# Head weights as 8 rows in a first small transfer; the third subtraction and the context products in other places

## The chip, the cores and the metric

The kernel runs on all 8 cores of one Trainium2 chip. Each core takes one batch element and does the whole network on it; the cores exchange nothing. The metric is the device time in microseconds (us) of the slowest core.

## The reference, cut

Four layers, each added to the stream `x` (128 tokens x 128 channels per core) behind a LayerNorm; the context `ctx` has 120 rows.

```python
x = x + xattn0(ctx, ctx, layernorm(x))     # 16 heads of 8; per head v,k,q = head @ Wv.T, Wk.T, Wq.T (8x8, the same for all heads)
                                           # softmax over the 120 keys, then @ Wo.T + bo
x = x + moe(layernorm(x))                  # 16 routed experts, top 4, and 2 shared, gelu
x = x + xattn1(layernorm(x), ctx, mask)    # Q = query @ Wq + bq, K = ctx @ Wk + bk, V = ctx @ Wv + bv, masked softmax, @ Wo + bo
q, k, v = three fast feed-forward trees of layernorm(x)   # 4 levels choose one of 16 leaves
x = x + softmax(q k^T / sqrt(128)) v
```

## The kernel before

All operands are fp32 unless said. Every engine has its own program, written out by hand in the order in which it runs; semaphores join them. TensorE (PE) runs nearly without a hole over the span, so its order decides where each product stands.

**Loads.** SP issues `pk` (packk: the context transposed and a group pattern) and `x_sb` (L214, L215), then waits for `px` and `pk` (L216, L217) before it issues `pb`, `pc` and the large ones (L218 to L227). ScalarE issues `px` (packx: x transposed, Wq and Wk of a head repeated over 128 rows, the bias; L317). Only these two queues carry loads.

**Front of layer 0.** Four products on zeros, 512 columns wide (`warm`, L566, L618), start TensorE. `wqrow` (L413) is a VectorE copy that repeats the 8 columns of Wq for 16 heads; L620 multiplies it with Wk over 128 equal groups of rows, and `blocks`, filled with 1/16 on the diagonal blocks (L244), cuts the head blocks out into `bd` (L416). XC0 (L623) is x centred and transposed, copied by ScalarE to `xcT0` (L319); XQ (L627) = `bd` x `xcT0`. VectorE runs LayerNorm's bn_stats, bn_aggr and eps (L418 to L422) and then pads the context (L424), POOL takes the power -1/2 (L268), and the transpose L571 spreads the result (`spread`, L631). Between these steps stand eight, eight and three narrow `warm` products (128 columns; L624, L628, L632). Then `scores` (L576, untransposed, only for the maximum) and `scoresT` (L583, transposed, from the normed queries).

**Softmax.** VectorE finds the negated maxima of group j (L431, four groups of four heads); `less_max(j)` (L590) subtracts them inside PSUM by a product; ScalarE takes the exponential of group j (L327) into `probT`; `denominators(j)` sums it over the keys with ones (L598, eight narrow tiled products), `values(j)` does the same with the context values into bank O. Order on TensorE (L637 to L660): scoresT, less_max 0, 5 warm, less_max 1, 3 warm, denominators 0, eps and stream products (L646, L647), less_max 2, Wo x Wv (L650), less_max 3, denominators 1 and 2, its centring (L655), the transposed stream (L656), denominators 3, values 0 to 3.

**Output of layer 0.** VectorE takes the reciprocal of the denominators (L439) and makes `onT` (L442). TensorE meanwhile does Wq x centring (L663, "AQ", copied to `aqc` by ScalarE, L332) and 3 warm, then waits for `onT` and does the output products L666 and L667. Behind these stand the products of the second attention that need only the context: `pc` x `pk` for K and V (L669, read by ScalarE into `kT1` and `vT1`, L342), the router product (L672), the first expert products (L680), the spread of the next LayerNorm, and `aqc` x `kT1` and bias x `kT1` (L689, L690), read by ScalarE into `aK` and `cB` (L348, L349), which POOL masks (L298 to L301).

**POOL.** It splits the leaf biases in three parts (L279 to L289), makes the mask terms (L291, L292), and only then `rstd_of(1)` (L293), the LayerNorm power of layer 1.

PSUM has eight banks; `DEN, O, CVO_P, CTXP` are banks 4 to 7 and held the scores before.

## Time and profile before

| | before |
|---|---|
| median of 3 runs | 46.19 us (46.09 to 46.52) |
| the profiled execution | 46.5 us, span 44.8 us on its slowest core |
| spans of cores 0 to 7 | 43.0, 44.8, 43.2, 44.7, 44.4, 43.7, 43.5, 44.4 us |
| PE busy, weight loads busy | 87%, 71% of the span |
| DVE, ACT, POOL busy | 52%, 41%, 43% |
| granted clock, mean per core | 0.987 to 1.000 |

The span runs from the first to the last instruction of a core; what lies around it adds 1.7 us in the profiled execution. PE is TensorE's products, PEld its weight loads, DVE VectorE, ACT ScalarE, POOL GpSimd, SP the engine that only issues transfers; "SPq" and "ACTq" are the queues. A chain of work is the sequence that ended last, followed back from the last instruction: at each step to what released it.

### The profile page before, as it was taken

Reading aid. Unit: us, or ns where it says so; the run is one execution under the profiler, and the core shown is the slowest. Engines: PE = TensorE matmul, PEld = TensorE weight load, DVE = VectorE, ACT = ScalarE, POOL = GpSimd, SP = SyncE. Lnnn points to the kernel's source line nnn. Section 1 sums busy time; section 2 is a strip of 40 time slices with the busy share of each in tenths; the row PEclk is TensorE's granted clock in tenths of the full one; section 3 lists DMA queues with packets and bytes.
Section 4 is the critical chain, followed back from the end, with each engine's and each line's share of the span. In section 5 each row is a group of like instructions: output and inputs, shape, how many; then the busy total and the mean of one; then the engine's idle time right before and its main releaser. Section 6 shows DMA issues by size and latency. Waiting matters only on the chain.

```text
span 44.8 us, 983 instructions; the slowest of 8 cores (43.0 to 44.8 us)
## 1 busy us (share of the span) xinstructions
PE 38.9 (87%) x359; PEld 31.7 (71%) x359; DVE 23.5 (52%) x70; ACT 18.5 (41%) x55; POOL 19.1 (43%) x42
## 2 busy tenths in 40 slices
PE   1956999999999999999997987999999999999400
PEld 1206997558696868989992736489799999996200
DVE  1913842039702572596928341917899694941020
ACT  0920222000929925769966222000361999105200
POOL 3782097199899801329200920080018099300000
PEclk9999999999999999999999999999999999999996
DMA  0262899989469999999520000000000000000001
GB/s 0 50 126 26 209 241 242 298 251 310 107 178 377 362 340 322 340 384 340 220 81 0 0 7 0 0 0 0 0 7 0 0 0 0 0 0 0 15 3 55
DMA packets 2012, 5.48 MB, mean 122 GB/s; under 512 B 599, under 2 KB 1367, under 8 KB 1751
## 3 DMA queue, kind: packets, MB, share of 16 engines
q1 hardware_dynamic: 1863, 5.34, 39.5%
q10 hardware_dynamic: 144, 0.07, 0.6%
q8 instruction: 3, 0.05, 0.4%
q14 instruction: 2, 0.02, 0.1%
HBM read 5.35 MB, written 0.07 MB: 121 GB/s over the span
## 4 chain that ended last, share of the span: by engine, by line
PE 77%; DVE 6%; DMA 5%; issue 2%; ACT 2%; POOL 1%; DVEq 0%
PE bank L747 13%; PE bank L775 12%; PE bank L566 6%; DMA px<-in_packx 5%; PE bank L680 5%; PE bank L598 5%; PE bank L576 4%; PE bank L709 4%; PE bank L590 2%; PE bank L583 2%; PE bank L620 2%; PE bank L571 1%; POOL rstd L237 1%; DVE wqrow L413 1%; PE bank L627 1%
## 5 line engine op out<-in xcount | busy, mean ns | idle before, releaser
L566 PE MATMUL bank<-zero 128*128 128x128 f16 (+1 forms) x37 | 6.8, 325 | 1.0 <-DVE zero L406 1.0
L313 POOL TENSOR_TENSOR hid<-biased,taken 128x512 f32<-128x512 f32 x3 | 3.9, 1295 | 4.3 <-ACT biased L383 4.3
L237 POOL TENSOR_TENSOR rstd<-ve,minushalf 128x1 f32<-128x1 f32 x3 | 1.7, 568 | 8.5 <-DVE ve L512 3.3
L566 PEld LDWEIGHTS bank<-zero 128*128 128x128 f16 x37 | 3.9, 131 | 1.7 <-DVE zero L406 1.0
L383 ACT ACTIVATE biased<-bank,pc 128x128 f32<-128x128 f32 x8 | 2.3, 368 | 6.2 <-PE bank L747 6.2
L327 ACT ACTIVATE probT<-bank 120x512 f32<-120x512 f32 x4 | 2.2, 597 | 5.1 <-PE bank L590 5.1
L747 PE MATMUL bank<-x3nT,w_sb 128*128 128x128 f32 x32 | 4.2, 280 | 0.0
L747 PEld LDWEIGHTS bank<-x3nT,w_sb 128*128 128x128 f32 x32 | 3.8, 192 | 0.1
L775 PE MATMUL bank<-hid,w_sb 128*128 128x128 f32 x32 | 3.8, 277 | 0.0
L775 PEld LDWEIGHTS bank<-hid,w_sb 128*128 128x128 f32 x32 | 3.7, 192 | 0.0
L431 DVE TENSOR_REDUCE negmax<-bank 128x4 bf16<-128x480 f32 x4 | 2.4, 650 | 1.9 <-PE bank L576 1.9
L383 ACT ACTIVATE biased<-scaled,pc 128x128 f32<-128x128 f32 x8 | 2.4, 406 | 0.0
L775 PE MATMUL bank<-w_sb,hid 128*128 128x128 f32 x16 | 2.3, 276 | 0.0
L541 DVE SCALAR_TENSOR_TENSOR hid<-biased,taken 128x512 f32<-128x512 f32 x2 | 2.2, 1092 | 0.1
L747 PE MATMUL bank<-x3cT,w_sb 128*128 128x128 f32 x16 | 2.2, 281 | 0.0
L747 PEld LDWEIGHTS bank<-x3cT,w_sb 128*128 128x128 f32 x16 | 2.0, 194 | 0.2 <-issue 0.2
L709 PE MATMUL bank<-down_sb,gated 128*128 128x128 f32 x16 | 2.1, 281 | 0.0
L775 PEld LDWEIGHTS bank<-w_sb,hid 128*128 128x128 f32 x16 | 2.0, 191 | 0.0
L583 PEld LDWEIGHTS bank<-xqn,ctxpad 32*120 32x120 f32 x32 | 1.4, 223 | 0.9 <-issue 0.9
L576 PE MATMUL bank<-ctxpad,xq 32*128 32x480 f32 x8 | 2.0, 1083 | 0.0
L680 PE MATMUL bank<-x1nT,up_sb 128*128 128x128 f32 x14 | 1.9, 282 | 0.0
L709 PEld LDWEIGHTS bank<-down_sb,gated 128*128 128x128 f32 x16 | 1.9, 191 | 0.0
(210 smaller groups left out, 86.7 us busy)
## 6 DMA issues: line engine op xcount, KB each, us to landing
w_sb<-in_w SPq DMA_DIRECT2D x2, 1536.0 KB, 14.2
up_sb<-in_up SPq DMA_DIRECT2D x1, 576.0 KB, 6.3
down_sb<-in_down SPq DMA_DIRECT2D x1, 576.0 KB, 8.3
pc<-in_packc SPq DMA_DIRECT2D x1, 301.5 KB, 4.0
pb<-in_packb SPq DMA_DIRECT2D x1, 193.0 KB, 3.1
leafb_sb<-in_leafb SPq DMA_DIRECT2D x1, 192.0 KB, 4.6
half_sb<-in_half SPq DMA_DIRECT2D x1, 96.0 KB, 8.2
px<-in_packx ACTq DMA_DIRECT2D x1, 72.5 KB, 2.4
```

The costliest lines, as they stand in the source:

```text
L313: pool.tensor_tensor(hid[:, 4 * g:4 * g + 4, :], biased[:, 4 * g:4 * g + 4, :], taken_of(g), ALU.mult).then_inc(s_hp, 1)
L327: act.activation(probT[:, j, :], SCT[j][0:S2, :], ACT.Exp, scale=SCALE).then_inc(s_p, 1)
L383: last = act.activation(biased[:, k, :], src, ACT.Relu, bias=pc[:, C_B1 + k:C_B1 + k + 1])
L431: dve.tensor_reduce(negmax[:, j, :], SC[j][:, 0:PER * S2].rearrange("t (p k) -> t p k", k=S2), AX.X, ALU.max, negate=True).then_inc(s_nm, 1)
L566: pe.matmul(where[:, 0:cols], zero[:, :].broadcast_to([128, 128]), zero[:, :].broadcast_to([128, cols]), start=True, stop=True, skip_group ...
L576: pe.matmul(SC[j][:, 0:PER * S2], xq[32 * j:32 * j + 32, :], ctxpad[32 * j:32 * j + 32, :, :].rearrange("d p k -> d (p k)"), start=True, s ...
L583: pe.matmul(SCT[j][0:S2, p * T:(p + 1) * T], ctxpad[32 * j:32 * j + 32, p, :], xqn[32 * j:32 * j + 32, :], start=(p == 0), stop=False, til ...
L598: last = pe.matmul(dst[32 * p:32 * p + 32, 0:T], pad[:, at:at + 32], probT[:, j, p * T:(p + 1) * T], start=(j == 0), stop=(j == GROUPS - 1 ...
L680: last = pe.matmul(UP[i][:, (c - c0) * T:(c - c0 + 1) * T], up0_sb[:, c * 128:(c + 1) * 128], src[:, :], start=True, stop=True)
L709: last = pe.matmul(Y1[:, 0:D], gated[:, c, :], down0_sb[:, c, :], start=(i == 0 and c == c0), stop=(c == GATED - 1), skip_group_check=True)
L747: last = pe.matmul(fup(g)[:, i * T:(i + 1) * T], w1_sb[:, c * 128:(c + 1) * 128], src[:, :], start=True, stop=True)
L775: return pe.matmul(FACC[net][:, 0:128], *((w, act) if net < 2 else (act, w)), start=start, stop=stop)
```

## The change

The head weights leave packx and come as an array of their own, `headw`, 8 rows of 136 numbers (Wq repeated 16 times, Wk once), in the first transfer of SP's queue; the VectorE copy goes, the fold product contracts over 8 rows, and `blocks` holds ones. `pk` is issued by ScalarE behind `px`. The narrow warm products become 5, 5, 2, 2 and none instead of 8, 8, 3, 5 and 3, and the last 3 go. The third subtraction, and with it Wo x Wv, AQ and the K product of the context, stand ahead of the first denominators, in bank 5 (`EARLY`), copied out by VectorE; the centring of Wo x Wv stands between denominators 1 and 2; the two products with `kT1` stand between the values and the output product; the V product stays behind it; the second half of an expert product moves behind the spread. On POOL `rstd_of(1)` comes ahead of the mask terms and of the last leaf addition.

```diff
@@ SP
-            sp.dma_start(pk[:, :], packk).then_inc(s_pk, 16)
+            sp.dma_start(heads[:, :], headw).then_inc(s_wh, 16)
             sp.dma_start(x_sb[:, :], x).then_inc(s_x, 16)
@@ POOL
-            pool.memset(blocks[:, :, :], 1.0 / HEADS).then_inc(s_bm0, 1)
+            pool.memset(blocks[:, :, :], 1.0).then_inc(s_bm0, 1)
...
-            pool.wait_ge(s_leaf, 5)
-            pool.tensor_tensor(lpart[2][:, :, :], lres0[:, :, :], lres[:, :, :], ALU.add).then_inc(s_leaf, 1)
+            rstd_of(1)
             pool.wait_ge(s_mask, 16)
             pool.tensor_scalar(mscale[:, :], mask_sb[:, :], SCALE, None, ALU.mult).then_inc(s_mk, 1)
             pool.tensor_scalar(mneg[:, :], mask_sb[:, :], -NEG, NEG, ALU.mult, ALU.add).then_inc(s_mk, 1)
-            rstd_of(1)
...
             pool.tensor_tensor(cmask[:, :], cmask0[:, :], mneg[:, :], ALU.add).then_inc(s_mk, 1)
+            pool.wait_ge(s_leaf, 5)
+            pool.tensor_tensor(lpart[2][:, :, :], lres0[:, :, :], lres[:, :, :], ALU.add).then_inc(s_leaf, 1)
@@ ScalarE
             act.dma_start(px[:, :], packx).then_inc(s_px, 16)
+            act.dma_start(pk[:, :], packk).then_inc(s_pk, 16)
...
-            act.wait_ge(s_aqp, 1)
-            act.activation(aqc[:, :], CVO_P[:, 256:256 + D], ACT.Copy).then_inc(s_cpr, 1)
...
-            for i, dst, kw in ((0, kT1, {"bias": pc[:, C_BK:C_BK + 1]}), (1, vT1, {"bias": pc[:, C_BV:C_BV + 1]})):
-                act.wait_ge(s_cp, 2)
-                act.activation(dst[:, :], CTXP[:, i * 128:i * 128 + S2], ACT.Identity, **kw).then_inc(s_cpr, 1)
+            act.wait_ge(s_cp, 4)
+            act.activation(aK[:, :], CTXP[:, 0:S2], ACT.Copy).then_inc(s_cpr, 1)
+            act.activation(cB[:, :], CTXP[:, 128:128 + S2], ACT.Copy).then_inc(s_cpr, 1)
+            act.activation(vT1[:, :], CTXP[:, 256:256 + S2], ACT.Identity, bias=pc[:, C_BV:C_BV + 1]).then_inc(s_cpr, 1)
             act.wait_ge(s_lsh, 1)
             act.activation(ltanh[:, :], lshift[:, :], ACT.Tanh, scale=0.5).then_inc(s_tanh, 1)
             act.wait_ge(s_xn, 1)
             act.activation(rb1[:, :], RB1[:, 0:T], ACT.Copy).then_inc(s_rb1, 1)
-            act.wait_ge(s_cp, 4)
-            act.activation(aK[:, :], CTXP[:, 0:S2], ACT.Copy).then_inc(s_cpr, 1)
-            act.activation(cB[:, :], CTXP[:, 128:128 + S2], ACT.Copy).then_inc(s_cpr, 1)
@@ VectorE
-            dve.wait_ge(s_px, 16)
-            dve.tensor_copy(wqrow[:, :, :], px[:, None, X_WQ:X_WQ + HD].broadcast_to([128, HEADS, HD])).then_inc(s_wq, 1)
...
             dve.wait_ge(s_cvop, 1)
-            dve.tensor_copy(cvoT[:, :], CVO_P[:, 0:D]).then_inc(s_cvoT, 1)
+            dve.wait_ge(s_aqp, 1)
+            dve.wait_ge(s_cp, 1)
+            dve.tensor_copy(cvoT[:, :], EARLY[:, 128:128 + D]).then_inc(s_cvoT, 1)
+            dve.tensor_copy(aqc[:, :], EARLY[:, 256:256 + D]).then_inc(s_cpr, 1)
+            dve.tensor_scalar(kT1[:, :], EARLY[:, 384:384 + S2], pc[:, C_BK:C_BK + 1], None, ALU.add).then_inc(s_cpr, 1)
@@ TensorE
-            pe.wait_ge(s_wq, 1)
-            pe.matmul(FOLD[:, 0:D], wqrow[:, :, :].rearrange("p h e -> p (h e)"),
-                      px[:, None, X_WK:X_WK + HD].broadcast_to([128, HEADS, HD]), start=True, stop=True).then_inc(s_fold, 1)
+            pe.wait_ge(s_wh, 16)
+            pe.matmul(FOLD[:, 0:D], heads[:, 0:D], heads[:, None, D:D + HD].broadcast_to([HD, HEADS, HD]), start=True, stop=True
+                      ).then_inc(s_fold, 1)
             pe.wait_ge(s_cen, 2)
+            pe.wait_ge(s_px, 16)
...
-            warm(8, cols=128)
+            warm(5, cols=128)
...
-            warm(8, cols=128)
+            warm(5, cols=128)
...
-            warm(3, cols=128)
+            warm(2, cols=128)
...
             less_max(0)
-            warm(5, DEN, 128)
+            warm(2, DEN, 128)
             less_max(1)
-            warm(3, DEN, 128)
+            pe.wait_ge(s_pb, 16)
+            pe.matmul(EARLY[:, 128:128 + D], pb[:, B_WO:B_WO + 128], pb[:, B_WV:B_WV + 128], start=True, stop=True).then_inc(s_cvop, 1)
+            pe.wait_ge(s_pc, 16)
+            pe.matmul(EARLY[:, 256:256 + D], pc[:, C_AQ:C_AQ + 128], cen[:, 0:D], start=True, stop=True).then_inc(s_aqp, 1)
+            pe.matmul(EARLY[:, 384:384 + S2], pc[:, C_AK:C_AK + 128], pk[:, CX_T:CX_T + S2], start=True, stop=True).then_inc(s_cp, 1)
+            less_max(2)
             denominators(0)
...
-            less_max(2)
-            pe.wait_ge(s_pb, 16)
-            pe.matmul(CVO_P[:, 0:D], pb[:, B_WO:B_WO + 128], pb[:, B_WV:B_WV + 128], start=True, stop=True).then_inc(s_cvop, 1)
             less_max(3)
             denominators(1)
+            pe.wait_ge(s_cvoT, 1)
+            pe.matmul(CVO_P[:, 0:DM], cvoT[:, :], cen[:, :], start=True, stop=True).then_inc(s_cvop, 1)
             denominators(2)
-            pe.wait_ge(s_cvoT, 1)
-            pe.matmul(CVO_P[:, 128:128 + DM], cvoT[:, :], cen[:, :], start=True, stop=True).then_inc(s_cvop, 1)
...
+            pe.matmul(CTXP[:, 0:S2], aqc[:, :], kT1[:, :], start=True, stop=True).then_inc(s_cp, 1)
+            pe.matmul(CTXP[:, 128:128 + S2], pc[:, C_BQ:C_BQ + 1].broadcast_to([128, 128]), kT1[:, :], start=True, stop=True).then_inc(s_cp, 1)
             pe.wait_ge(s_cvoc, 1)
-            pe.wait_ge(s_pc, 16)
-            pe.matmul(CVO_P[:, 256:256 + D], pc[:, C_AQ:C_AQ + 128], cen[:, 0:D], start=True, stop=True).then_inc(s_aqp, 1)
-            warm(3, WARM0, 128)
             pe.wait_ge(s_onT, 1)
...
-            for i, w in ((0, C_AK), (1, C_AV)):
-                pe.matmul(CTXP[:, i * 128:i * 128 + S2], pc[:, w:w + 128], pk[:, CX_T:CX_T + S2], start=True, stop=True
-                          ).then_inc(s_cp, 1)
+            pe.matmul(CTXP[:, 256:256 + S2], pc[:, C_AV:C_AV + 128], pk[:, CX_T:CX_T + S2], start=True, stop=True).then_inc(s_cp, 1)
...
-            moe_up(RAW, xcT[1]).then_inc(s_mraw, 1)
+            pe.matmul(UP[RAW][:, 0:T], up0_sb[:, 0:128], xcT[1][:, :], start=True, stop=True)
             pe.wait_ge(s_r, 1)
             spread(RB1, 1).then_inc(s_rb, 1)
-            pe.wait_ge(s_cpr, 3)
-            pe.matmul(CTXP[:, 0:S2], aqc[:, :], kT1[:, :], start=True, stop=True).then_inc(s_cp, 1)
-            pe.matmul(CTXP[:, 128:128 + S2], pc[:, C_BQ:C_BQ + 1].broadcast_to([128, 128]), kT1[:, :], start=True, stop=True
-                      ).then_inc(s_cp, 1)
+            pe.matmul(UP[RAW][:, T:2 * T], up0_sb[:, 128:256], xcT[1][:, :], start=True, stop=True).then_inc(s_mraw, 1)
             pe.wait_ge(s_xn, 1)
```

## Rows read from the trace of the kernel before

**Rows 1.** The head of the page: the slowest core's span.

```profile
span 44.8 us, 983 instructions; the slowest of 8 cores (43.0 to 44.8 us)
```

**Rows 2.** Chain of work, slowest core (1): start us, us, what.

```profile
0.80 2.38 DMA px<-in_packx
...
3.78 0.80 PE bank L620 x2
4.57 0.43 PE bank L623 x2
5.00 0.85 PE bank L566 x8
5.85 0.53 PE bank L627 x2
...
7.24 0.21 PE bank L571
...
7.77 1.92 PE bank L576 x8
9.69 1.01 PE bank L583 x32
10.70 0.36 PE bank L590 x4
11.06 0.29 PE bank L566 x5
...
11.74 0.43 PE bank L598 x8
...
13.62 0.61 PE bank L598 x16
14.23 0.42 PE bank L655 x2
14.65 0.22 PE bank L656 x2
...
16.71 0.49 PE bank L666 x2
...
42.42 0.35 DVE out_sb L559
```

**Rows 3.** The same chain on the fastest core (0).

```profile
7.04 1.02 PE bank L576 x8
8.05 0.87 PE bank L583 x32
8.93 0.36 PE bank L590 x4
...
40.67 0.35 DVE out_sb L559
```

**Rows 4.** Timeline of core 1: start us, us, engine, line, operation, operands.

```profile
0.98 1.89 PE L566 MATMUL bank<-zero 128*128 128x512 f16 x4 [0.98 <-DVE zero L406]
...
4.82 0.28 DVE L418 BATCH_NORM_STATS2 stats<-x_sb 128x6 f32<-128x128 f32 x1
...
5.04 0.28 ACT L319 ACTIVATE xcT<-bank 128x128 f32<-128x128 f32 x1 [2.53 <-PE bank L623]
...
5.66 0.83 POOL L268 TENSOR_TENSOR rstd<-ve,minushalf 128x1 f32<-128x1 f32 x1 [2.02 <-DVE ve L422]
...
13.66 1.00 POOL L289 TENSOR_TENSOR lpart<-lres 128x384 bf16<-128x384 f32 x1
...
15.30 0.96 DVE L439 RECIPROCAL rden<-bank 128x128 f32<-128x128 f32 x1 [0.32 <-PE bank L598]
```

**Rows 5.** Transfers of core 1: tile, queue, operation, count, KB, us from issue to landing.

```profile
pc<-in_packc SPq DMA_DIRECT2D x1, 301.5 KB, 4.0
...
x_sb<-in_x SPq DMA_DIRECT2D x1, 64.0 KB, 3.1
out<-out_sb SPq DMA_DIRECT2D x1, 64.0 KB, 1.6
```

More of the change, by code:

```diff
@@ L43 @@
 GONE = -3e38
[L46 removed]
+X_T, X_BO, X_END = 0, 128, 129
 CX_T, CX_G, CX_END = 0, 120, 124
@@ L56, with build @@
 H_END = NETS * 128
-def build(nc: bass.Bass, x, packx, packk, packb, packc, half, mask, maskT, up0, down0, w1, w2, leafb, out):
+def build(nc: bass.Bass, x, headw, packx, packk, packb, packc, half, mask, maskT, up0, down0, w1, w2, leafb, out):
     stack = ExitStack()
@@ L138, in build @@
         x3full, out_sb = sb("x3full", [T, D]), sb("out_sb", [T, D])
-        s_x, s_px, s_pk, s_half, s_pb, s_pc, s_mask = (
-            sem(n + "_loaded") for n in ("x", "packx", "packk", "half", "packb", "packc", "mask"))
+        s_x, s_wh, s_px, s_pk, s_half, s_pb, s_pc, s_mask = (
+            sem(n + "_loaded") for n in ("x", "head_weights", "packx", "packk", "half", "packb", "packc", "mask"))
         s_up0, s_down0, s_w1, s_w2, s_leafb = (sem(n + "_loaded") for n in ("up0", "down0", "w1", "w2", "leafb"))
@@ L863, in _layout @@
     shared = {
-        "half": half, "packc": packc,
+        "headw": np.concatenate([np.tile(f["L0_xattn_Wq"], (1, HEADS)), f["L0_xattn_Wk"]], axis=1), "half": half, "packc": packc,
         "up0": np.concatenate([up, up_shared], axis=1), "down0": np.concatenate([down, down_shared], axis=1),
@@ L882, in _layout @@
     return cores
-ORDER = ("x", "packx", "packk", "packb", "packc", "half", "mask", "maskT", "up0", "down0", "w1", "w2", "leafb")
+ORDER = ("x", "headw", "packx", "packk", "packb", "packc", "half", "mask", "maskT", "up0", "down0", "w1", "w2", "leafb")
 def kernel(**inputs):
```

16 lines of the change are left out of this document (9 added, 7 removed).

## The prediction

> **What bounds the kernel now.** I read the page's head first, then the chain of work of the slowest core, the same chain of the fastest, and only then timelines of the two stretches that the change touches. The page's head [rows 1] shows that the eight cores, which run the same program on data of the same size, lie 1.8 us apart, and the metric is the slowest. The chains say where this comes from. On core 1 the score product L576 takes 1.92 us and the transposed scores L583 1.01 us [rows 2]; on core 0 they take 1.02 us and 0.87 us [rows 3]. From the first subtraction L590 to the last vector instruction the cores agree: 42.42 - 10.70 = 31.72 us on core 1, 40.67 - 8.93 = 31.74 us on core 0. So everything behind L590 is common to all, and the slow core is slow ahead of it, where TensorE is still at the lower of its two clocks (1.2 GHz instead of 2.4). L583 at the high clock is 0.87 us, and core 1 needs 0.14 us more; work at half rate for 0.28 us gives just that, so core 1's clock rises at about 9.69 + 0.28 = 9.97 us.
>
> What had the engine done before? It starts with four warm-up products at 0.98 us [rows 4], whose chain ends by 2.87, then has nothing until L620 at 3.78 us [rows 2], because L620 waits for the packx transfer (landed at 3.18 us) and for a copy of it on VectorE. From 3.78 us on it is fed without a hole. The rise on core 1 comes 9.97 - 3.78 = 6.2 us after the start of that unbroken stretch. The clock that the page prints does not show this ramp, so the rate must be read from durations.
>
> After L590 the chain is nearly all TensorE in program order, with one VectorE wait inside it: the reciprocal L439 (0.96 us) starts at 15.30 us, when the last denominator product is done [rows 4], and L666 at 16.71 us [rows 2] waits for the product made with it.
>
> **The change, part by part.**
>
> *Head weights.* The small transfer goes first on SP's queue at 0.80 us, and L620's product waits for it alone. No row shows an 8-row load. The nearest are the output store, 64 KB with 1.6 us to landing [rows 5], and packx, 72.5 KB with 2.38 us [rows 2]. So it lands between 2.4 and 3.18 us. The warm-up products release the engine a little before 2.87 us [rows 4]. I take 2.75 us for the fold product, near the store, since 4 KB is smaller still; the other end is 3.2 us. The VectorE copy between packx and the fold is gone with it.
>
> The Trainium skill (DMA: Bandwidth & Descriptors, Rules for kernel authors) says that under 64 KB a transfer is mostly overhead, which speaks against an early landing. By it the small load would land with packx, and the sum below would be up to 0.45 us worse. No row of this kernel decides it: 64 KB take 1.6 us in one place and 3.1 in another [rows 5].
>
> *Front chain.* Centred input (XC0): the fold keeps 0.6 us of the engine (its 0.80 us chain less the fill that the next one overlaps) and packx, now first in its queue, has landed: 3.35 us, against 4.37 us now (chain entries such as L623's 4.57 [rows 2] stand 0.2 us behind an engine's start). Its copy on ACT starts 0.67 us behind it, at 5.04 us today, and takes 0.28 us [rows 4], so XQ starts 1.1 us behind XC0, at 4.45 us. Five warm-ups instead of eight save 3 x 0.106 us (0.85 us for 8 [rows 2]), but here the copy ends last and the saving is only 0.2 us. Behind XQ (0.53 us [rows 2]) five warm-ups of 0.106 let the spread L571 go 1.07 us later, at 5.5 us. The second path to it is LayerNorm: bn_stats 4.82, POOL's rstd from 5.66 for 0.83 us [rows 4], 1.7 us in all from bn_stats. It starts 1.04 us behind the fold, thus at 3.8 us, if x has landed: rstd at 5.5 us too. The x load shows 3.1 us from its issue [rows 5], which comes some 0.4 us behind the first at 0.80; that would be 4.35 us, and with this bound the spread is at 6.1 us. I take 5.6 us against 7.03 us now (7.24 in the chain [rows 2]). The scores start 0.5 us later, at 6.1 us instead of 7.7 (7.77 in the chain).
>
> *The clock.* Now the unbroken feeding would begin at 0.98 us instead of 3.78, if the hole closes. With the same 6.2 us the latest core rises at 7.2 us. The score product has run cold for 1.1 us by then, half rate, leaving 0.47 us; with 0.87 us for L583, L590 starts at 8.55 us. Small holes stay (0.1 us ahead of the fold, 0.15 ahead of XQ, 0.1 ahead of the spread), so I take 8.7 us against 10.70: -2.0 us. If the rise does not move at all (9.97 us), the front is still 1.4 us earlier, but L583 and what follows run cold: L590 at about 9.7, -1.0 us.
>
> *Between the first subtraction and the reciprocal.* Warm-ups go from 5 + 3 to 2: six at the high clock are 6 x 0.057 = 0.34 us (0.29 us for five [rows 2]) saved. Two fp32 products come in, AQ and AK, at 0.22 us each as L656: +0.44 us. The third, WO x WV, and the third subtraction only move. The first denominators need only the first exponential, which ends earlier. The denominators of groups 1 and 2, a run of 16 that took 0.61 us, are split by the centring product L655, and the product L656 (0.22 us) now follows a tiled run. A run of 8 alone is 0.43 us, and a full product behind a tiled one 0.42 us [rows 2]. So 0.61 + 0.42 + 0.22 = 1.25 us becomes 0.43 + 0.42 + 0.43 + 0.42 = 1.70 us: +0.45 at most; chain ends overlap, and I take +0.35 (lower end 0.1). Together +0.45 us.
>
> The Trainium skill (TensorEngine Tiling (Array Packing), Key Properties) has it that a change of tiling mode drains TensorE. The 0.42 against 0.22 us of the rows agrees. If the drain cost nothing the split would be free.
>
> *Around the output product.* The two context products move behind the values, 0.44 us, where AQ and three warm-ups were; the reciprocal covers both. L666 stays 1.4 us behind the reciprocal's start. Cover gone, it would cost 0.4 us. VectorE takes three copies of about 0.29 us well ahead of the reciprocal; ScalarE loses one.
>
> *Behind it.* One context product instead of two stands ahead of the router product, and two fewer behind the spread of the next LayerNorm, 0.22 us each as L656. But VectorE and ScalarE work between these steps (the copy that the router waits for, the shift of the logits) stays as it is and soon decides: of the 0.66 us I count 0.15, with 0 and 0.4 as ends.
>
> *POOL and queues.* The 1.00 us addition at 13.66 [rows 4] and the two mask steps move behind the rstd step, which now comes some 1.5 us earlier. They fall into POOL's later idle time and cost nothing; left ahead of it they would hold the rstd step up by part of that 1.00 us. The vpad copy keeps its place. packk now goes second on ACT's queue, so SP, which waits for it, issues packb and all behind it 0.1 to 0.3 us later. packc (4.0 us to landing [rows 5], issued some 0.4 us behind packx's landing) lands near 7.9 us and is wanted behind two subtractions, two warm-ups and Wo x Wv, near 9.7 us.
>
> **Sum.** Front and clock -2.0, middle +0.45, behind -0.15: -1.7 us on a span of 44.8 us [rows 1], 43.1 us. The profiled execution took 46.5 us, 0.3 above the median of the runs shown (46.19), which makes the middling rise before a little earlier than the profiled one, so against the median I count 1.5 us: 44.7 us.
>
> **Rivals.**
> 1. *The clock rises earlier* (forecast): 44.7 us, 44.2 to 45.1. For it: the two chains, the hole at 2.87 to 3.78. Chance 0.55.
> 2. *The holes that stay are enough to keep the rise late*, or the small load lands with packx: fold at 3.2, rise near 9.5, L590 at 9.7. -1.0 + 0.45 - 0.15 = -0.7 us, 45.5 us (45.1 to 45.7). For it: I have no row for a stretch with such holes. Chance 0.25.
> 3. *x decides*: it lands at 4.35 us, the spread waits for LayerNorm until 6.1 us with TensorE idle for 0.6 us, the rise stays near 9.9. L590 at 10.1: -0.6 + 0.3 = -0.3 us, 45.9 us, within 1%. Against it: x now stands behind 4 KB in its queue and no longer behind packk. Chance 0.12.
> 4. *Slower*: that same idle stretch, where three warm-ups fewer stand, delays the rise beyond 10.7 us. Everything to it runs at half rate, so L590's work ends no earlier than today, and the middle's +0.3 us stands alone, with up to 0.3 us for products run cold: 46.6 to 46.9, taken as 46.8 us. It decides once the hole ahead of L571 exceeds about 0.5 us. Chance 0.08.
>
> **How the numbers follow.** About 1% is what a measurement of this kernel can tell from no change. Faster by over 1% (below 45.73 us) holds rivals 1 and 2: 0.80. Same: 0.12. Slower: 0.08. The range 44.2 to 45.9 us leaves out little of 1, the top of 3, and all of 4; the forecast's own range is 44.2 to 45.1.
>
> **What would show it.** Fold product at 2.7 to 2.8 us; no TensorE hole from 0.98 us; XC0 at 3.35, the spread at 5.6, scores at 6.1 us; L583's counterpart 0.87 us on all cores; cores less than 1.2 us apart; the first subtraction of the slowest core before 8.9 us; from there to the last vector instruction 0.3 us longer than 31.7. Wrong would be a spread of cores as today, a fold near 3.2 us, or idle time at the spread.

## The result and the profile after

| | before | after |
|---|---|---|
| median of all executions | 46.15 us (45.85 to 48.01, 20 runs) | 46.86 us (46.06 to 47.77, 20 runs) |
| ratio after to before | | 1.008, 95% interval 1.004 to 1.012 |
| the profiled execution | 46.5 us | 46.43 us |
| spans of cores 0 to 7 | 43.0 to 44.8 us | 44.6 44.0 43.9 43.9 43.1 44.1 44.7 43.7 us |
| first subtraction (timeline) on cores 0 to 7 | 8.88 10.62 9.13 10.57 10.28 9.56 9.38 10.26 us | 9.88 9.08 9.60 9.68 8.63 9.83 9.98 9.47 us |

The change made the kernel 0.8% slower by this ratio, within the 1% that I called the same, though the interval reaches 1.2%; I had predicted 44.7 us. Every ratio here leaves out the executions over 1.5% above the fastest of their kernel, and those in which one die ran over 1% longer at a lower clock: 11 of 20 for the changed kernel and at least 5 of 20 for the kernel before, whose medians over all executions lie 1.5% apart.

Below, a core or a product is called cold at the low clock and warm at the high one. In a timeline the scores take 1.98 us cold and 1.09 us warm; between the two the clock rose while they ran.

The chain of work of the slowest core after the change (core 6: start us, us, what):

```profile
0.98 1.89 PE bank L565 x4
2.87 0.72 PE bank L619 x2
3.59 0.72 PE bank L623 x2
...
6.50 1.91 PE bank L575 x8
8.42 1.63 PE bank L582 x32
10.05 0.36 PE bank L589 x4
10.53 0.22 PE bank L589 x4
...
16.47 0.46 PE bank L669 x2
...
41.91 0.35 DVE out_sb L558
```

Against [rows 2] the scores start 1.27 us earlier (6.50 instead of 7.77), and TensorE has no hole ahead of them. But the score product takes 1.91 us, and the transposed scores L582 take 1.63 where L583 took 1.01: both run cold nearly to the end. By the reckoning of the prediction (what L582 took over 0.87 us, in work at half rate), the clock rises at 8.42 + 2 x 0.76 = 9.94 us, where it rose at 9.97 before. So the first subtraction comes 0.65 us earlier (10.05 instead of 10.70), not 2.0. From there to the last vector instruction it is 41.91 - 10.05 = 31.86 us against 31.72.

The timeline of the same core shows the front (start us, us, engine, line, operation, operands; idle time ahead and its releaser):

```profile
2.80 0.79 PE L619 MATMUL bank<-heads 8*128 8x128 f32 x2
3.52 0.80 PE L623 MATMUL bank<-px,cen 128*128 128x128 f32 x2
...
5.87 0.42 PE L570 MATMUL bank<-ident,rstd 128*128 128x128 f32 x1
...
6.43 1.98 PE L575 MATMUL bank<-ctxpad,xq 32*128 32x480 f32 x8
```

The transfers differ between cores. On core 6 they came as planned, on core 1 packk took 3.8 us. Core 1's chain begins with it:

```profile
1.20 3.76 DMA pk<-in_packk
5.04 0.33 SPq L219
5.41 5.07 DMA pc<-in_packc
10.53 0.49 PE bank L645 x2
```

SP waits for packk before it issues packb (5.04 us here, 3.37 on core 6), so packc lands at 10.5 us and the AQ product waits for it. Cores 1, 2, 4 and 5 had packk landing 3.2 to 3.8 us after issue, the others 2.1 to 2.2; before, all eight had 2.1 to 2.2. Late landings are not new, though. Before, x was the last of three early loads and took 3.0 to 3.1 us on five of the eight cores; after the change it is late on one. So the change mostly moved the lateness from x to packk, for which SP waits.

The output store was longer too, on the two slowest cores, 0 and 6 (core 6: tile, queue, operation, count, KB, us from issue to landing):

```profile
out<-out_sb SPq DMA_DIRECT2D x1, 64.0 KB, 2.0
```

It was 1.6 us [rows 5] on all cores before. On core 6 the front thus gives 0.65 us, the rest takes 0.14 and the store 0.4: the spans are 44.7 and 44.8 us.

In what follows "mean over the cores" is the mean of the eight spans, taken over all executions of a kernel. It varies less than the slowest core of one execution: 43.8 us for the kernel before (four sets of executions: 43.78, 43.80, 43.84, 43.83), 44.15 us for the changed one, +0.35 us. The time itself goes by the slowest core, and where the two differ I give both.

The profiled execution of the kernel before lies above its mean: its eight spans have the mean 43.96 us. From the first subtraction to the end of the span its cores take 34.1 to 34.2 us, all alike, so a mean span of 43.80 us puts the mean first subtraction at 43.80 - 34.13 = 9.67 us, an estimate, and not at the 9.83 us of that execution. The changed cores take 34.48 us on the mean (34.2 to 34.9), and 44.15 - 34.48 is 9.67 us too. If that one execution stands for the others, the front gained nothing on the mean core, and the 0.35 us are lost behind the first subtraction.

### The profile page after: what moved, and what is told of

It reads as the page before. It is cut to its first block, busy times and chain, and to the rows that moved or that the text cites. A ratio compares the mean times of both kernels' runs of the same rounds, so it can differ in the third digit from the quotient of the medians.

```text
span 44.7 us, 954 instructions; the slowest of 8 cores (43.1 to 44.7 us)
## 1 busy us (share of the span) xinstructions
PE 38.8 (87%) x343; PEld 31.2 (70%) x343; DVE 23.3 (52%) x71; ACT 18.1 (40%) x53; POOL 19.1 (43%) x42
## 4 chain that ended last, share of the span: by engine, by line
PE 79%; DVE 7%; issue 3%; ACT 2%; POOL 1%; DVEq 0%
PE bank L745 13%; PE bank L773 12%; PE bank L565 8%; PE bank L597 5%; PE bank L575 4%; PE bank L707 4%; PE bank L681 4%; PE bank L582 4%; PE bank L589 2%; PE bank L623 2%; PE bank L619 2%; PE bank L627 2%; POOL rstd L238 1%; PE bank L729 1%; PE bank L807 1%
## 5 line engine op out<-in xcount | busy, mean ns | idle before, releaser
L565 PE MATMUL bank<-zero 128*128 128x128 f16 (+1 forms) x21 | 5.2, 374 | 1.0 <-DVE zero L403 1.0
L565 PEld LDWEIGHTS bank<-zero 128*128 128x128 f16 x21 | 2.5, 136 | 1.7 <-DVE zero L403 1.0
L582 PEld LDWEIGHTS bank<-xqn,ctxpad 32*120 32x120 f32 x32 | 2.0, 319 | 0.9 <-issue 0.9
L681 PEld LDWEIGHTS bank<-x1nT,up_sb 128*128 128x128 f32 x14 | 1.7, 191 | 0.4 <-DVE x1nT L401 0.4
```

Source lines behind the costliest of these rows:

```text
L565: pe.matmul(where[:, 0:cols], zero[:, :].broadcast_to([128, 128]), zero[:, :].broadcast_to([128, cols]), start=True, stop=True, skip_group ...
L582: pe.matmul(SCT[j][0:S2, p * T:(p + 1) * T], ctxpad[32 * j:32 * j + 32, p, :], xqn[32 * j:32 * j + 32, :], start=(p == 0), stop=False, til ...
L681: last = pe.matmul(UP[i][:, (c - c0) * T:(c - c0 + 1) * T], up0_sb[:, c * 128:(c + 1) * 128], src[:, :], start=True, stop=True)
```

## Is it the fold over 8 rows?

**Padded to 128 rows.** The changed kernel with the head array filled up with zeros:

```diff
-sb("heads", [HD, D + HD])                    # 8 rows
+sb("heads", [128, D + HD])                   # rows 0 to 31 loaded (24 of them zeros), the rest cleared by VectorE
```

> The changed kernel, with the head weights padded to 128 rows: rows 0 to 31 are loaded (8 real, 24 zero), rows 32 to 127 are cleared on the chip, and the fold product contracts over 128 rows, at the same place and with the same result. Theory A (a product over 8 rows does not feed the clock as one over 128 rows does, so the unbroken feeding begins only behind the fold, and the rise comes no sooner than 7.07 us on any core of the changed kernel): now several of the eight cores rise between 4.5 and 6.9 us, the latest no later than about 8 us, the mean span of the cores falls from 44.0 to about 43.2 us, and the time from 46.6 to about 45.5 us. Theory B (the small holes ahead of the fold, ahead of XQ and ahead of the spread keep the clock low, or the rise does not depend on the feeding): rises stay between 7 and 10.4 us, mean span 44.0, time 46.3 to 46.9 us.

Measured: 48.38 us (47.79 to 48.74, 4 runs), ratio 1.032 (1.023 to 1.041). The time went up, but the clock did what I had hoped for. Core 6, timeline:

```profile
2.67 0.71 PE L623 MATMUL bank<-heads 128*128 128x128 f32 x2
3.17 0.64 PE L627 MATMUL bank<-px,cen 128*128 128x128 f32 x2
...
5.96 1.09 PE L578 MATMUL bank<-ctxpad,xq 32*128 32x480 f32 x8
...
7.87 0.42 PE L592 MATMUL bank<-diag,negmax 128*120 128x128 bf16 x4
```

Scores in 1.09 instead of 1.98 us, on seven of eight cores, and the first subtraction at 7.57 to 8.63 us there. TensorE idled for 0.34 to 0.87 us ahead of the spread on six of the eight cores, and on five of these six the scores were warm all the same. What took the gain back is told under the loads.

**The same question with the hole filled otherwise.** Two runs of the kernel before with six wide warm-up products, so that TensorE multiplies zeros from 0.98 until the fold. One keeps its fold over 128 rows, one has the change's front with 8 rows.

```diff
             pe.wait_ge(s_zero, 1)
-            warm(4)
+            warm(6)
```

> The kernel before with one edit: six wide warm-up products instead of four, so that TensorE multiplies zeros over full 128x128 arrays from 0.98 us until the fold, where before it stood idle from 2.87 to 3.78 us. Nothing else moves: same loads, same fold over 128 rows, same order. Theory A (the clock rises a fixed time behind the start of unbroken feeding with full products, and the fold over 8 rows of the changed kernel was no such feeding): two more at 0.47 us end at 3.8 us, the front chain stays within 0.1 us of before, and the rise comes near 7.2 us on all cores instead of 6.7 to 10; the scores, started at 7.0 to 7.7, take 1.02 instead of up to 1.92 us everywhere; the first subtraction stands at 8.9 to 9.7 us on every core (slowest before: 10.6), the cores lie under 1.2 us apart, and the time falls by 0.8 to 1.0 us (45.3 us, ratio 0.98). Theory B (the rise does not depend on what TensorE did before 3.8 us, but on chance or on the dense stretch from the fold on): three to five cores still have cold scores at 1.9 us, ratio 1.00 within 0.4%.

> The kernel before with the front of the change and six wide warm-up products: it differs from the kernel before with six wide ones in the fold, which contracts over 8 rows and not 128 (with packk behind packx on ScalarE's queue, five narrow products where eight were, and VectorE's copy gone). Feeding with full products runs here from 0.98 to 3.8 us without a hole in either. Theory A (the 8-row fold itself breaks the feeding, so that it counts from behind the fold, 4.2 us): scores at about 7.0 us are cold (1.9 to 2.0 us) on five or more cores, and the first subtraction stands at 9.4 to 10.5 us there. Theory B (only the idle time after the wide products mattered, and the changed kernel's 8-row fold is as good as a full one): scores take 1.09 us on all cores, first subtraction at 8.6 to 9.0 us, as with the 128-row fold.

With 128 rows (core 7, timeline):

```profile
0.98 2.74 PE L566 MATMUL bank<-zero 128*128 128x512 f16 x6 [0.98 <-DVE zero L406]
3.52 0.67 PE L620 MATMUL bank<-px,wqrow 128*128 128x128 f32 x2
...
6.59 1.09 PE L576 MATMUL bank<-ctxpad,xq 32*128 32x480 f32 x8
...
8.50 0.41 PE L590 MATMUL bank<-diag,negmax 128*120 128x128 bf16 x4
```

With 8 rows (core 2, timeline):

```profile
0.98 2.75 PE L565 MATMUL bank<-zero 128*128 128x512 f16 x6 [0.98 <-DVE zero L407]
3.66 0.79 PE L619 MATMUL bank<-heads 8*128 8x128 f32 x2
...
7.29 1.98 PE L575 MATMUL bank<-ctxpad,xq 32*128 32x480 f32 x8
```

With 128 rows all eight cores of the profiled execution had the scores at 1.09 us and the first subtraction at 8.50 to 9.00 us. Of four executions two took 45.06 and 45.27 us, ratio 0.983 (0.969 to 0.996); the other two, the profiled one among them, took 48.22 and 47.46 us, so the median of the four is 46.36 us, no better than before (46.18). What held the profiled one up comes behind the scores and is told under the late mask steps. The mean over the cores is 43.15 us. With 8 rows seven cores took 1.64 to 1.98 us, with first subtractions at 9.76 to 10.44 us (the only execution, 46.62 us, mean over the cores 44.23). One core of eight had warm scores all the same: on core 3 XC0 took 0.49 us where it takes 0.80 elsewhere, so its clock had risen by 4.3 us, within the fold at the latest. Up to the scores neither kernel lets TensorE idle from 0.98 us on, but for 0.17 us on one core with 128 rows and 0.52 us on core 3 with 8. What they differ in is the rows of one 0.7 us product, and the loads and narrow products, which the padded run had like the change. So in three pairs of runs (the changed kernel and its padded form, these two, and the front alone and its padded form below) the clock came late on most cores with the 8-row product in the front and early on most without, in one profiled execution of each. A further padded kernel, below, had it early on four of its eight cores only. How the chip weighs such a product, the runs don't say; the next rows show a rival that they don't separate from its height.

The Trainium skill (TensorE: Matmul & The Clock Gate, Part 1) has the low clock as the default and activity as what releases it, and says that the point of release varies from run to run. Core 3 fits the second: its clock rose some 4 us or more ahead of those of the other cores. For the first, these traces add that an engine that the profile shows as busy may stay at the low clock.

**The 8-row product also costs time of its own.** Its chain entry and that of XC0 behind it are 0.72 us each (above). The kernel with padded rows and freer loads, run further below, has on its core 0:

```profile
2.87 0.47 PE bank L622 x2
3.35 0.43 PE bank L626 x2
```

at the same low clock: 1.44 instead of 0.90 us, so 0.54 us more for a short and a full product in a row. The weight loads differ (core 2 of the 8-row run with six wide products, then core 0 of that padded kernel, timelines):

```profile
3.66 0.50 PEld L619 LDWEIGHTS bank<-heads 8*128 8x128 f32 x2 [0.83 <-issue]
```

```profile
2.55 0.50 PEld L622 LDWEIGHTS bank<-heads 128*128 128x128 f32 x2 [0.58 <-DMA heads<-in_headw]
```

The 8-row weights load only when their product starts (3.66 us), with no wait that the profile shows, and so do those of XC0 behind it (4.38). The padded ones load from 2.55 us, 0.12 us ahead of their product, and XC0's 0.21 us ahead of theirs. So the 8-row front also leaves stretches in which weights load and little is multiplied. Whether these or the height of the product keep the clock low, no run tells apart. My sum had 0.6 us for the fold and 1.1 us from XC0 to XQ; after the change they are 0.72 and 1.26 us, which accounts for the 0.27 us by which the spread came later than predicted (5.87 instead of 5.6).

**More narrow warm-ups.** The changed kernel with 8, 8 and 3 narrow products in the front instead of 5, 5 and 2:

```diff
-            warm(5, cols=128)      # twice
+            warm(8, cols=128)
...
-            warm(2, cols=128)
+            warm(3, cols=128)
```

> The changed kernel with the narrow warm-up products of the front back at 8, 8 and 3 instead of 5, 5 and 2. Theory A (the 8-row fold): rises still between 7 and 10.4 us; everything in the front comes 0.2 + 0.32 + 0.1 = 0.5 us later on a cold core, so the time rises by 0.2 to 0.5 us. Theory B (the holes that fewer warm-up products leave): the holes close, some cores rise between 4.5 and 6.9 us, and the time falls below 46.2 us.

46.52 us (10 runs), ratio 0.998 (0.991 to 1.006), mean over the cores 43.98. The scores started at 7.0 us; one core had them warm, the others' clocks rose past 8 us. The mean is between the change and the kernel before: that neither confirms that the number of narrow products sets the clock nor wholly excludes it.

## Is it the loads?

**The other order of loads.** The changed kernel with packk second on SP's queue and x second on ScalarE's:

```diff
@@ SP
-            sp.dma_start(x_sb[:, :], x).then_inc(s_x, 16)
+            sp.dma_start(pk[:, :], packk).then_inc(s_pk, 16)
@@ ScalarE
-            act.dma_start(pk[:, :], packk).then_inc(s_pk, 16)
+            act.dma_start(x_sb[:, :], x).then_inc(s_x, 16)
```

> The changed kernel with packk second on SP's queue (behind the head weights) and x second on ScalarE's queue (behind packx): the two change places. Theory C (the load that SP waits for before it issues packb and packc lands late, 3.2 to 3.8 us behind its issue, on four of eight cores, since it is the last of the four to be started): packk lands by 3.3 us on nearly all cores, packb is issued by 3.5 us everywhere, no core waits for packc, and the slow cores of the changed kernel's runs (45.5 us and over) vanish: time 0.3 to 0.6 us less. Rival: x or packk is late by chance on half the cores, whichever queue it is in; then x is late instead and bn_stats starts at 4.4 us instead of 3.84 on those cores, which costs 0.3 us, and the time stays within 0.2 us.

47.55 us (4 runs), ratio 1.021 (1.012 to 1.029): slower than the change. packk was now on time on six cores, but x took 3.2 to 3.4 us on five, and on those the spread waits for it (core 5, timeline):

```profile
6.37 0.47 PE L570 MATMUL bank<-ident,rstd 128*128 128x128 f32 x1 [0.29 <-POOL rstd L269]
...
6.99 1.98 PE L575 MATMUL bank<-ctxpad,xq 32*128 32x480 f32 x8
8.75 1.93 PE L582 MATMUL bank<-xqn,ctxpad 32*120 32x128 f32 x32
10.61 0.68 PE L589 MATMUL bank<-diag,negmax 128*120 128x128 bf16 x4
```

This looks like my third and fourth rival in one: TensorE idles 0.29 us ahead of the spread, the transposed scores stay cold to their end (1.93 us), and so does the first subtraction (0.68 us). But it is not shown that the idle time does it: core 1 stayed cold as long with no such wait listed, and in the padded run longer waits left the scores warm. Each queue starts two loads, the second at about 1.2 us. Late is most often the second of ScalarE's queue, packk in the change and x here, and less often the second of SP's (x on one core after the change, packk on two here).

**SP doesn't wait for packk.** The changed kernel with one wait less on SP:

```diff
             sp.wait_ge(s_px, 16)
-            sp.wait_ge(s_pk, 16)
             sp.dma_start(pb[:, :], packb).then_inc(s_pb, 16)
```

> The changed kernel with one wait taken from SP: it waits for packx only, not for packk, before it issues packb, packc and the large loads (every reader of packk still waits for packk itself). Theory A (packk lands 1.2 us late on about half the cores and SP holds all later loads back for it, which costs waits at AQ, at ScalarE's mask scaling and on POOL): packb issued at 3.1 to 3.5 us on all cores, no wait at AQ, the mask scaling ahead of 15 us, packk perhaps a little later still but ahead of 6 us and wanted at 6.4; the clock rise unchanged; time falls by 0.3 to 0.5 us: ratio 0.995 to 1.000 of the kernel before. Theory B (late packk is hidden anyway; what the change gave back went to the cold front alone): ratio 1.005 to 1.010 as for the changed kernel.

46.98 us (46.47 to 47.48, 4 runs) beside 46.18 of the kernel before, mean over the cores 44.20: nothing gained. packb was issued at 2.8 us, but packk then took 3.6 to 4.0 us on seven of eight cores, and x 3.0 to 3.4 on four. On core 2 the spread waited again (0.33 us, by POOL's rstd), and its first subtraction came at 10.45 us. With the wait gone, packk and x landed late on more cores instead (seven and four, for four and one). The Trainium skill (DMA: Bandwidth & Descriptors, Rules for kernel authors) says that transfers issued by several engines share the same DMA engines and interleave. This run agrees: packb goes out earlier on SP's queue, and packk, on ScalarE's, lands later.

**Where a warm front meets the loads.** In the padded kernel of the first section, cores 2 and 7 took 45.3 and 45.9 us. Core 7's chain:

```profile
1.22 3.55 DMA pk<-in_packk
...
7.59 9.48 DMA maskT_sb<-in_maskT
17.09 0.20 ACT mscaleT L335
...
17.38 0.27 ACT square L339 x2
```

maskT is 0.1 KB, issued seventh behind SP's wait, with larger transfers ahead of it, and takes 9.5 us. ScalarE waits for it ahead of the square that LayerNorm 1 needs. TensorE then runs dry, and its windows (busy us of each engine, granted clock, DMA share, GB/s) show what follows:

```profile
15.00:20.00 5.00, 3.58 (x21) 2.86 (x22) 2.32 (x14) 1.61 (x9) 2.95 (x5) 0.92 0.88 297
20.00:25.00 5.00, 5.00 (x35) 4.94 (x34) 2.35 (x9) 3.22 (x7) 2.22 (x5) 0.74 0.84 344
```

That is 1.4 us idle in the first stretch, 0.97 us of it in one wait, and a mean clock of 0.74 in the next. Hence:

```diff
@@ against the padded kernel; SP
-            sp.wait_ge(s_pk, 16)
@@ ScalarE
-            act.wait_ge(s_maskT, 16)
-            act.activation(mscaleT[:, :], maskT_sb[:, :], ACT.Copy, scale=SCALE).then_inc(s_mT, 1)
-            act.activation(mnegT[:, :], maskT_sb[:, :], ACT.Copy, scale=-NEG, bias=NEG).then_inc(s_mT, 1)
             act.wait_ge(s_y0, 1)
             act.activation(square[:, :], X1[:, 0:DM], ACT.Square, scale=float(D) ** -0.5, accum_out=ve[:, 1:2]).then_inc(s_ve, 1)
+            (the three lines from above)
```

> The changed kernel with three edits: the fold over 128 rows (the head array padded with zeros, as in the run with that edit alone), SP waits for packx only, and ScalarE's two mask steps stand behind the square instead of ahead of it. Theory A (the fold over 128 rows brings the early clock, and its gain of 1.5 us was eaten by late loads through SP's wait for packk and by the square queued behind maskT): first subtraction at 7.6 to 8.6 us on most cores, from there to the end 32 us, slowest core below 42.8 us, time 44.3 to 45.0 us, ratio 0.96 to 0.98. Theory B (the loads themselves are the wall: with TensorE 1.5 us earlier it waits for packc, up0, leafb and maskT wherever they are issued): AQ or POOL's leaf chain waits, the clock falls in the hole, and the ratio is 1.00 or above.

46.99 us (44.94 to 47.99, 10 runs): the mean over the cores fell to 43.23, cores 0 and 3 came to 41.7 and 42.0 us, and one execution took 44.94. But in nine of ten executions some core took over 44 us, and the median is above that of the kernel before (46.18): cores 4 to 7 of the profiled one had x 2.8 to 4.0 us after issue, cold scores, and the first subtraction at 10.1 to 10.9 us. Late x alone doesn't explain these cores. On cores 1 and 2 it took 3.6 and 3.5 us, TensorE idled 1.50 and 1.01 us ahead of the spread, and the scores were warm; core 4 had no such wait and stayed cold, with its fold over 128 rows. On core 7 the clock had risen by 4.23 us (XQ in 0.46 us), and behind 2.00 us of idle time the scores took 1.92 us. So the padded fold brings the early clock on many cores, not on all, and what decides on the others stays open. Both theories had hold of a part, and the metric, the slowest core, goes by the second.

The last try kept the large loads back for x instead: the kernel before with the change's front, padded, SP waiting for packx and x, mask steps behind the square.

```diff
             sp.wait_ge(s_px, 16)
-            sp.wait_ge(s_pk, 16)
+            sp.wait_ge(s_x, 16)
```

> The kernel before with the front of the change, the head array padded with zeros to 128 rows, SP waiting for packx and x (not packk) before it issues packb and the rest, and ScalarE's mask steps behind the square; behind the first subtraction it is the kernel before. Theory A (padded fold brings the clock, x landing at 1.9 to 2.1 us after issue where nothing large is issued beside it, the middle of the kernel before is 0.4 us shorter than the changed one's): first subtraction at 7.5 to 8.1 us on cores whose x is on time, 8.6 on others, cores 41.4 to 42.8 us, time 43.8 to 44.8 us, ratio 0.95 to 0.97. Theory B (of the four first loads one is late on about half the cores whatever is behind it; with x it lets TensorE idle at the spread, with packk it is harmless): two to five cores with x landing 3 us after issue or more, cold scores there, those cores at 44 us and more, time 45.8 us or above, ratio 0.99 to 1.01.

48.05 us (6 runs), ratio 1.036 (1.028 to 1.044). Seven of eight cores had warm scores, but x still took 3.2 to 3.3 us on five, SP issued packb at 4.5 us there, and the leaf biases decided (core 6, chain):

```profile
1.24 3.27 DMA x_sb<-in_x
...
5.43 5.84 DMA leafb_sb<-in_leafb
...
18.23 0.56 POOL rstd L238
```

POOL's leaf steps stand ahead of LayerNorm 1's power, so this ends at 18.8 us, where the spread L571 behind it starts at 16.81 us on the fastest core of the kernel before.

## The front alone and the middle alone

The kernel before with the change's front (head transfer, packk on ScalarE's queue, 8-row fold, 5, 5 and 2 warm-ups), and the kernel before with all of the change but its front:

```diff
@@ front alone; SP
-            sp.dma_start(pk[:, :], packk).then_inc(s_pk, 16)
+            sp.dma_start(heads[:, :], headw).then_inc(s_wh, 16)
...
@@ middle alone; TensorE
-            warm(5, DEN, 128)
+            warm(2, DEN, 128)
             less_max(1)
-            warm(3, DEN, 128)
+            pe.wait_ge(s_pb, 16)
+            pe.matmul(EARLY[:, 128:128 + D], pb[:, B_WO:B_WO + 128], pb[:, B_WV:B_WV + 128], start=True, stop=True).then_inc(s_cvop, 1)
...
```

> The kernel before with the front of the change alone: head weights as 8 rows first, packk behind packx, 5, 5 and 2 warm-ups; everything from the first subtraction on as before. From the first subtraction to the last vector instruction it takes the 31.7 us of before. Theory: packc is wanted only behind the values, so late packc costs nothing here. The front gains 0.6 us on the slowest core (first subtraction at about 10.05 instead of 10.70 us), so 45.5 us. If instead the front itself costs time by its late packk, 46.2 us or more.

> The kernel before with all of the change but its front: head weights still inside packx, fold over 128 rows, VectorE's copy, packk first on SP's queue, eight, eight and three narrow warm-ups; the moved subtraction, the early context products in bank 5, their copies on VectorE, the new places of POOL's steps as in the change. Theory A (the loss lies in the front and its loads, the middle is neutral): loads as before, L590's counterpart at 8.9 to 10.6 us per core as before, from there to the last vector instruction 31.7 to 31.9 us, ratio 1.000 to 1.005. Theory B (the middle is what costs, and the front's gain was real): from the first subtraction to the end 32.2 us or more, ratio 1.010 or above. Theory C (the middle gains and the front spoils it): ratio below 0.995.

Front alone: 46.69 us (10 runs), ratio 1.007 (1.002 to 1.012), mean over the cores 44.06. Its first subtractions stand at 8.57 to 10.45 us, on the mean 0.27 us earlier than in the profiled execution before (9.57 instead of 9.83), and yet its spans are no shorter (mean 43.98 against 43.96), since from the first subtraction to the end it takes 34.41 us for 34.13. Core 1 shows why: first subtraction at 8.71 us, span 44.6, with the late packk, the leaf biases and POOL's chain (start us, us, what):

```profile
1.22 3.21 DMA pk<-in_packk
...
5.37 5.59 DMA leafb_sb<-in_leafb
...
17.93 0.56 POOL rstd L237
```

Middle alone: 47.09 us (4 runs), ratio 1.023 (1.012 to 1.034), mean over the cores 44.24, +0.44 us. From the first subtraction to the end of the span it is 34.5 us on its cores, 34.1 before. For this run I had expected a neutral middle, against the +0.3 us of the forecast. To see the middle without the scatter of the clock, I put it on the six-wide kernel with late mask steps, which itself is:

> The kernel before with two edits: six wide warm-up products instead of four, and ScalarE's two mask steps (which wait for maskT) behind the square instead of ahead of it. Theory A (six wide products bring the high clock ahead of the scores on all cores, and the executions of that kernel in which one core took 45.7 to 46.5 us are those in which maskT landed late, the square stood behind it and TensorE fell idle and lost its clock): first subtraction at 8.5 to 9.0 us on all cores, cores 42.4 to 43.5 us, mean over the cores 43.0 to 43.1 us against 43.8 of the kernel before, no core above 44, median time 45.0 to 45.3 us, ratio 0.975 to 0.985. Theory B (such executions come from something else, a late leafb or a lower clock of its own): as with six wide products alone, one core in half of the executions above 45.5 us, median 46.3 us.

> The kernel with six wide warm-up products and late mask steps, plus the change's middle (third subtraction and early context products ahead of the first denominators, their copies on VectorE, POOL's new order, three subtraction gaps of 2 and 0 warm-ups instead of 5 and 3); head weights as in the kernel before. So the middle is priced with every core at the high clock. Theory A (the middle costs 0.3 to 0.5 us wherever it stands: more full products between tiled runs, and with the high clock the second subtraction waits for VectorE's second maximum, so that the warm-ups taken out save next to nothing): first subtraction at 8.5 to 9.0 us, from the first to the second one 0.47 us instead of 0.41 with two warm-ups, from the first subtraction to the output product 6.6 us instead of 6.1, to the end of the span 34.5 instead of 34.1, mean over the cores 43.45 us, ratio 0.983. Theory B (the cost seen with the middle alone was disturbance, the middle is neutral or gains with a warm front): mean over the cores 42.9 to 43.1 us, ratio 0.974 or below.

| | six wide, mask late | and the change's middle |
|---|---|---|
| median | 45.11 us (44.95 to 47.23, 6 runs) | 46.13 us (45.50 to 46.63, 10 runs) |
| ratio to before | 0.974 (0.968 to 0.981) | 0.992 (0.986 to 0.999) |
| mean over the cores | 43.05 us | 43.38 us |

The first is the best kernel of the study, 2.6% faster than before. Its profiled execution had all cores at 42.6 to 43.4 us, first subtractions at 8.46 to 9.02. The middle costs its mean core 0.33 us, and its median 1.0 us. Part of the second is again a late maskT: it took 12.0 us on the slowest core of the profiled execution (core 6, 44.1 us), and ScalarE's copies and the router's tanh stand behind the mask steps there. Core 4 of each, first without the middle (chains), then with it:

```profile
8.55 0.36 PE bank L590 x4
...
9.21 0.22 PE bank L590 x4
...
11.48 0.61 PE bank L598 x16
...
14.57 0.49 PE bank L666 x2
```

```profile
8.62 0.36 PE bank L590 x4
9.10 0.38 PE bank L590 x4
...
11.72 0.36 PE bank L598 x8
12.08 0.42 PE bank L656 x2
12.49 0.36 PE bank L598 x8
...
15.19 0.46 PE bank L669 x2
```

From the first subtraction to the output product: 6.02 us without, 6.57 with, +0.55. The run of 16 denominators has become two of 8 with a full product behind each: to the next run of narrow products (12.73 and 13.27 us in these chains) it is 1.25 us without and 1.55 with, +0.30. And the warm-up products taken out bring nothing at first: from the start of the first subtraction to the end of the second it is 9.21 + 0.22 - 8.55 = 0.88 us without the middle and 9.10 + 0.38 - 8.62 = 0.86 us with it, though three products fewer (0.17 us) stand between. VectorE's four maxima take 2.35 us from 7.76 us on in that core's timeline, so the second ends at 7.76 + 2 x 0.59 = 8.94 us, and the subtraction that needs it starts at 9.04. In the changed kernel the cold transposed scores let VectorE run ahead, and the same stretch took 10.53 + 0.22 - 10.05 = 0.70 us.

**Late mask steps.** With six wide products alone two of four executions had one core at 45.7 and 46.5 us. The second is the profiled one: on core 2 maskT landed 11.6 us after issue, the square started behind it (17.69 us instead of about 15.1), TensorE waited 2.02 us for POOL's rstd, and the windows of that core show the clock fall:

```profile
20.00:25.00 5.00, 5.00 (x35) 5.00 (x33) 2.58 (x9) 3.33 (x8) 1.61 (x4) 0.70 0.87 364
```

against 1.00 in the same window of core 7. With the mask steps behind the square five of six executions lay at 44.95 to 45.52 us; in the last one core took 45.4 us; what held it, no profile shows.

## Why the prediction was wrong

The step that failed is the one on the clock: "Now the unbroken feeding would begin at 0.98 us instead of 3.78, if the hole closes", and with it the same 6.2 us. The hole closed, and the rise did not move: by the same reckoning from the durations of the scores it lies at 7.1 to 9.9 us over the cores after, at 6.7 to 10.0 before. So the term of -2.0 us for the front and the clock came to -0.65 us on the slowest profiled core and, by the estimate above, to nothing on the mean one. The reasoning from the hole was sound for full products, as six wide ones show (first subtraction 8.50 to 9.00 us on all cores, where I had 8.7 for the slowest). The 8-row product, which I took for as good as the others, was the difference, by its height or by the weight loads that it leaves uncovered. The 6.2 us were no constant either: before, the rise comes 3.3 us (core 0) to 6.2 us (core 1) behind the start of the feeding. My second rival had the sign of this (rise at 9.5, first subtraction 9.7, "holes that stay") but put it down to idle time, of which there was none.

Point by point:

- *What bounds the kernel.* Held: the low clock ahead of L590 makes the slow cores, and closing the hole on the kernel before took 0.65 us off the mean core. It took 1.7% off the time in two of four executions, and with late mask steps 2.6%.
- *Small load first.* Held: the fold started at 2.80 us, with no wait, for 2.75 predicted. Its side effect was missed: packk, now the second load of ScalarE's queue and one of four, lands over a microsecond later on about half the cores. I had SP's issues 0.1 to 0.3 us later; they were 0.2 to 0.3 us on four cores and 1.5 to 1.9 us on the others.
- *Front chain.* XC0 at 3.52 for 3.35, XQ 4.78 for 4.45, spread 5.87 for 5.6, scores 6.43 for 6.1: each right to 0.2 or 0.3 us. What is missing is the price of a short product beside full ones, 0.54 us more for the pair; I had carried the 0.6 us over from the 128-row fold.
- *Clock.* First subtraction of the slowest core 9.98 to 10.05 for 8.7; even the fallback that I named for a rise at 9.97 us was 9.7.
- *Middle.* +0.45 and -0.15 predicted, +0.30 together. Measured, from the first subtraction on, +0.14 on the slowest core and +0.35 on the mean one; the whole span of the mean core rose by 0.33 and 0.44 us in the runs that price the middle alone. To the output product it cost this on core 6 (16.47 - 10.05 = 6.42 against 16.71 - 10.70 = 6.01: +0.41) and what is behind it gave back 0.27. The size was right for the mean core, and so was the split of the denominators (0.30 us for 0.35); the share that VectorE's second maximum sets was not in my working. On the time the middle weighed more: the medians rose by 0.9 us (47.09 against 46.18) and 1.0 us in these two runs, of which I can show only the late maskT and, in two of the four executions of the middle alone, 2.2 us instead of 1.7 outside the slowest core's span.
- *packc in time.* It landed by 7.9 us as predicted on the four cores with packk on time; on core 1 at 10.5 us, later than the AQ product wanted it: from the first subtraction to the output product core 1 took 7.15 us, core 4, with the same warm transposed scores (1.04 us), 6.63, so the price was 0.5 us.
- *POOL.* The new order costs nothing that I could find. Whether it helps with late leaf biases was not tried alone.
- *Store.* 0.4 us on the two slowest cores, not foreseen; it occurs on single cores in other runs too (up to 2.5 us), and its cause stays open.

Over the cores it is +0.28 us for the front alone, +0.44 for the middle alone and +0.35 for both, so the two don't add up. A part is that VectorE's maxima cost less where the transposed scores are cold (the second subtraction took 0.22 us in the chain of core 6 and 0.38 in the warm run); the rest stays open.

## What to carry to other kernels

To bring the high clock forward, fill the first hole with full-height products and look at the durations behind it; an engine that the profile shows as busy, with an 8-row product among its work, may stay cold. Before moving one more small transfer to the head, look at which one is now started last and who waits for it: a wait of the issuing queue hands a microsecond to everything behind it. With a front that is earlier, take waits for late small loads off the path of the next LayerNorm first.

## What the runs showed of the hardware

- Two kernels with TensorE busy from 0.98 us on, one with an 8-row product at 3.66 us and one with a 128-row product at 3.52 (loads and narrow products differ too): seven of eight cores still cold at 7.29 us, or all warm at 6.59 to 7.09. Zeros in the padded rows were as good as numbers: the padded change had warm scores on seven of eight cores.
- An 8-row fp32 product and the full one behind it took 1.44 us at the low clock, two full ones 0.90; the weight loads of the first pair started only with their products (3.66 and 4.38 us).
- Of four loads of 4 to 65 KB started within 0.5 us on two queues, a second one took 3.2 to 3.8 us instead of 2.0 on about half of the cores, whichever array it was; of three loads, the last took 3.0 to 3.1 us on five of eight.
- A 0.1 KB transfer behind large ones took 7.4 to 12.0 us to land.
- 1.4 us of idle TensorE within 5 us was followed by a stretch at a mean granted clock of 0.74, and an idle wait of 2.00 us by cold scores where the product ahead of it had been warm. Waits of 1.01 and 1.50 us on two other cores of that run left the scores warm.
